# A two-layer graph and mixture-of-experts kernel: the middle LayerNorm and the first expert's gate on ScalarE, residual sums and norm weight on GpSimd, with a new order and bank table

## The chip, the cores and the metric

One Trainium2 chip, one of its cores. The time is the device time of one execution in microseconds (us), the median of several runs. The profile is of one execution of its own.

## The reference: what is computed

There are 16 graphs of 512 nodes with 256 features each, and an integer adjacency matrix of 512 x 512 for each graph. The computation is four residual steps on `x`:

```
x = x + L0_gnn(layernorm(x), adj)   # attention: leaky relu, masked softmax over 512, times values, then elu
x = x + L0_ffn(layernorm(x))        # 4 experts, top 2, silu; out_w; y = xf + out; norm_w * y / rms(y)
x = x + L1_gnn(layernorm(x), adj)   # attention that keeps the 16 largest of each row, then elu
x = x + L1_ffn(layernorm(x))        # 8 experts, top 2: fc1 (256 -> 2 x 512), silu(h1) * h2, fc2
```

The first three steps belong to one graph at a time. The last one gathers the rows of all graphs by expert.

## The kernel before

**Two stages.** The graph stage does the first three steps and the router of the fourth, graph by graph. Each finished graph scatters its normalized rows to lists by expert in DRAM. The expert stage (from 1129 us on in the profile) walks those lists in tiles of 256 rows. The change touches only the graph stage.

**A cycle.** A graph's work is cut into named steps, and each engine has its own list of them in `CYCLE`. One pass over the lists is a cycle. An entry has a lag: in cycle n an engine does the step for graph n - lag. Three graphs are in flight in three slots `u` (slot 1 lies in the space `late`, so its tiles show that name in the profile). 16 graphs take 18 cycles. Each engine runs its list strictly in order, and `run_graphs` unrolls it. The engines meet only in semaphores.

**The steps that matter here**, for a graph in layer l (0 or 1), tile t of 128 rows, half h of two tiles:

- TensorE: `xn<j>h<h>` turns normalized (or raw) rows (4 transposes), `sd0` 16 narrow products for the attention vectors, `row<l>` and then `s<l>t<t>` the attention scores in a PSUM bank, `p<l>t<t>` turns the probabilities, `attn<l>t<t>` multiplies with the values, `logits0`, `z<t>` the four experts' hidden layer (two banks), `comb`, `out` the output product, `wh` layer 1's weights, `logits1` and `choice` the router.
- VectorE: `stats` and the `bn_stats` inside `elu` and `x2` are the LayerNorm statistics. `max<l>h<h>`, `kth`, `keep<l>t<t>` are the row maxima, the 16th largest value and the masked probabilities (`keep0` reads only SBUF; `keep1` is two instructions, the second reading PSUM). `elu<l>h<h>` computes min(exp, 1) + relu - 1 + x in two instructions (L1178, L1183). `xn1h<h>` is the middle LayerNorm (L1114). `top0` ends the gates of the four experts. `g<t>` sums gate times hidden over four experts (L1214, L1216). `yh` adds the residual to the output product (L1225), `x2h<h>` applies 1/rms and the norm weight and adds to x (L1232, L1234). `top1`, `slots` end the router. `sd1` prepares `row1`.
- ScalarE: `link` converts the adjacency matrix, `exp`, `pt`, `attn` (two activations, L643 and L644), `xt`, `z<t>` (silu, L657), `xn0` and `xn3` (LayerNorms, L617), `yh` (square sums), `wh`, `row`.
- GpSimd: the power -1/2 of the variances (`stats`, `x2`), `split` (expert weights of the last step into two float16 parts: L509, L511, L515, 1024 columns each, two splits in a cycle until all 24 are done, at 762 us), `send` (8 indirect DMAs of a finished graph, L543).

A PSUM bank is given to each tile by the table `BANK_NO`. Before TensorE writes a bank it waits until its earlier use has been read.

## Time and profile before

| | |
|---|---|
| median of 3 runs | 1740.18 us (1738.85 to 1740.54) |
| the profiled execution: its own time | 1740.9 us |
| its span, first to last instruction | 1738.6 us |
| graph stage / expert stage | up to 1129 us / from 1129 us |
| busy share of the span: TensorE, VectorE, ScalarE, GpSimd | 90%, 75%, 58%, 35% |
| mean granted TensorE clock | 0.93 of full speed |

Busy means that an instruction of the engine was running. A granted clock of 1.00 is 2.4 GHz and one of 0.50 is 1.2 GHz. An engine that waits for a port inside an instruction counts as busy. "Idle before" is time in which an engine waited ahead of an instruction, with the instruction that released it.

### The profile page before, as it was taken

Reading aid. Unit: us, or ns where it says so; the run is one execution under the profiler, and the core shown is the slowest. Engines: PE = TensorE matmul, PEld = TensorE weight load, DVE = VectorE, ACT = ScalarE, POOL = GpSimd, SP = SyncE. Lnnn points to the kernel's source line nnn. Section 1 sums busy time; section 2 is a strip of 40 time slices with the busy share of each in tenths; the row PEclk is TensorE's granted clock in tenths of the full one; section 3 lists DMA queues with packets and bytes.
Section 4 is the critical chain, followed back from the end, with each engine's and each line's share of the span. In section 5 each row is a group of like instructions: output and inputs, shape, how many; then the busy total and the mean of one; then the engine's idle time right before and its main releaser. Section 6 shows DMA issues by size and latency. Waiting matters only on the chain.

```text
span 1738.6 us, 36444 instructions
## 1 busy us (share of the span) xinstructions
PE 1568.2 (90%) x10576; PEld 1187.8 (68%) x10577; DVE 1302.8 (75%) x4155; ACT 1007.8 (58%) x2144; POOL 602.3 (35%) x645
## 2 busy tenths in 40 slices
PE   5789889989989989989999986399999999999996
PEld 3466566565565565665666654289999999999996
DVE  4689899899899899889888786356666666666664
ACT  3466666667667667667666654155555555555553
POOL 1232353353353353343133122323333333333333
PEclk9889889889889889889989987699999999999998
DMA  5211221221221231222011051424344344443443
GB/s 160 73 55 50 79 92 53 76 94 55 74 93 55 74 95 54 73 80 73 14 62 38 1 207 38 112 47 64 61 68 65 61 64 63 67 66 61 64 68 46
DMA packets 91249, 121.62 MB, mean 70 GB/s; under 512 B 9619, under 2 KB 70163, under 8 KB 91030
## 3 DMA queue, kind: packets, MB, share of 16 engines
q1 hardware_dynamic: 53126, 72.49, 13.8%
q0 software_dynamic: 26848, 36.54, 12.7%
q10 hardware_dynamic: 11184, 11.48, 2.0%
q8 instruction: 45, 0.74, 0.2%
q14 instruction: 46, 0.38, 0.1%
HBM read 67.10 MB, written 53.37 MB: 69 GB/s over the span
## 4 chain that ended last, share of the span: by engine, by line
PE 80%; DVE 15%; ACT 2%; DMA 1%; issue 1%; POOL 1%; SPq 0%; POOLq 0%; DVEq 0%; ACTq 0%
PE bank L916 22%; PE bank L831 12%; PE bank L933 11%; PE bank L855 10%; PE bank L870 4%; PE bank L821 4%; PE bank L813 3%; PE bank L758 3%; DVE top L1140 2%; PE bank L852 2%; DVE top L1156 2%; PE bank L899 2%; DVE xn L1144 2%; PE bank L878 2%; DVE stage L1165 1%
## 5 line engine op out<-in xcount | busy, mean ns | idle before, releaser
L916 PE MATMUL bank<-xt,f1h 128*128 128x256 f16 x2272 | 377.8, 273 | 3.3 <-DVE xt L1316 3.3
L560 POOL DMA_INDIRECT out<-whx,tsel x142 | 221.4, 1559 | 392.3 <-ACT whx L707 314.1
L916 PE MATMUL bank<-xt,late 128*128 128x256 f16 x1136 | 310.5, 273 | 0.0
L1332 DVE SCALAR_TENSOR_TENSOR S<-bank,bsel,S 128x256 f32<-128x256 f32 x284 | 137.3, 483 | 152.6 <-ACT S L693 152.6
L916 PEld LDWEIGHTS bank<-xt,f1h 128*128 x2272 | 222.8, 98 | 30.3 <-issue 4.0
L693 ACT ACTIVATE S<-bank,bsel 128x256 f32<-128x256 f32 x284 | 134.1, 472 | 109.6 <-PE bank L916 109.4
L933 PE MATMUL bank<-f2h,xn 128*128 x1136 | 197.5, 273 | 0.0
L831 PE MATMUL bank<-whx,S 128*128 128x256 f32 x704 | 183.8, 408 | 1.2 <-ACT S L644 0.6
L707 ACT ACTIVATE whx<-whx,gsel 128x256 f32<-128x256 f32 x142 | 64.5, 501 | 167.1 <-DVE whx L1351 167.1
L933 PE MATMUL bank<-late,xn 128*128 x568 | 154.8, 273 | 0.0
L831 PEld LDWEIGHTS bank<-whx,S 128*128 128x128 f32 x704 | 139.0, 207 | 23.1 <-issue 4.1
L525 POOL TENSOR_SCALAR nmean<-mv 128x4 f32<-128x4 f32 x32 | 6.6, 205 | 379.1 <-DVE mv L1106 378.7
L855 PE MATMUL bank<-ewh,S 128*128 128x512 f16 x352 | 121.1, 385 | 0.0
L916 PEld LDWEIGHTS bank<-xt,late 128*128 x1136 | 111.5, 98 | 13.1
L933 PEld LDWEIGHTS bank<-f2h,xn 128*128 128x128 f16 x1136 | 111.2, 98 | 12.1
L1320 DVE SCALAR_TENSOR_TENSOR xn<-S,xn 128x256 f16<-128x256 f32 x284 | 117.9, 415 | 0.0
L685 ACT ACTIVATE xn<-S 128x256 f16<-128x256 f32 x284 | 116.1, 409 | 0.0
L633 ACT ACTIVATE stage<-bank,b 128x512 f32<-128x512 f32 x88 | 60.2, 684 | 67.2 <-DVE b L1150 35.9
L821 PE MATMUL bank<-ident,S 128*128 128x128 f32 x352 | 64.9, 321 | 37.6 <-DVE S L1167 33.2
L543 POOL DMA_INDIRECT rows<-pay,slot x88 | 87.0, 989 | 32.3 <-issue 25.9
L1140 DVE MAX8 top<-bank 128x8 f32<-128x512 f32 x128 | 83.3, 688 | 11.0 <-PE bank L807 10.9
L497 POOL TENSOR_SCALAR ve<-mv 128x4 f32<-128x4 f32 (+1 forms) x80 | 22.4, 280 | 195.1 <-DVE mv L1106 192.5
(274 smaller groups left out, 3595.5 us busy)
## 6 DMA issues: line engine op xcount, KB each, us to landing
pay<-rows SPq DMA_DIRECT2D x72, 265.0 KB, 2.8
adj<-in_adj SPq DMA_DIRECT2D x16, 1024.0 KB, 7.6
...
```

The source lines that it names most:

```text
L543: eng.indirect_dma_start(rows, bass.IndirectOffsetOnAxis(slot[:, u, k, t:t + 1], 0), pay[u][:, t, :], None).then_inc(s_scat[u], 16)
L560: eng.indirect_dma_start(out, bass.IndirectOffsetOnAxis(tsel[:, q, s:s + 1], 0), ys[q][:, s, :], None, compute_op=ALU.add).then_inc(s_add, 16)
L685: eng.activation(ah[v][:, c, :], av[c], ACT.Copy, scale=SX / SZ).then_inc(s_ah, 1)
L693: eng.activation(th[c], pmm[c][:, 0:SLOTS], ACT.Silu, scale=1.0 / SZ, bias=bsel[:, v, c:c + 1]).then_inc(s_th, 1)
L821: ins = eng.transpose(o[:, m * P:(m + 1) * P], S[u][:, t, m * P:(m + 1) * P], ident[:, :])
L831: ins = eng.matmul(o[:, 0:D], PT[u][:, t, m, :], val[:, m, :], start=(m == 0), stop=(m == T - 1))
L855: ins = eng.matmul(o[:, :], xh[u][:, s, c, t * P:(t + 1) * P], w[:, c, g * BANK:(g + 1) * BANK], start=False, stop=(c == KC - 1 and s == 1))
L916: ins = eng.matmul(pmm[c][:, half * SLOTS:(half + 1) * SLOTS], w[:, bass.ds(e, 1), k, f:f + P].rearrange("p e f -> p (e f)"), gxh[v][:, s, ...
L933: ins = eng.matmul(o, x[q][:, c, s * P:(s + 1) * P], w[:, bass.ds(e, 1), c, :].rearrange("p e f -> p (e f)"), start=(m == 0), stop=(m == 3 ...
L1140: did(eng.max(top[:, u, t, :], bank_of(u, ("s", l, t))[:, :]))
L1320: eng.scalar_tensor_tensor(al[v][:, c, :], av[c], SX / SZ, ah[v][:, c, :], ALU.mult, ALU.subtract).then_inc(s_al, 1)
L1332: eng.scalar_tensor_tensor(av[c], pmm[c][:, SLOTS:2 * SLOTS], bsel[:, v, HC + c:HC + c + 1], th[c], ALU.add, ALU.mult).then_inc(s_av, 1)
```

## The change

Five steps change their engine or form, and the order and the bank table are new.

1. `xn1` moves from VectorE (one tensor_scalar for each tile) to ScalarE (one activation for each tile, with `shift` as bias). GpSimd makes `shift` for it: two more small instructions for each half.
2. `elu`: new GpSimd steps `res<l>h<h>` compute relu - 1 and add x (two instructions of 128x512). VectorE's `elu` is one instruction, min(exp, 1) plus that sum, and waits for `s_res`.
3. `z` / `g`: ScalarE multiplies the first expert's hidden tile with its gate behind the two silus of each tile. It waits for the gates (`s_dif`). VectorE's `g` sums the other three, and begins only when both silus of the tile and that product are done.
4. `x2`: new GpSimd steps `nw<h>` multiply y with the norm weight (one instruction of 128x512). VectorE's `x2` is then one instruction for each tile, and needs no separate addition.
5. In the new order `row1`, `attn0t1` to `attn0t3`, `p0t2`, `p0t3`, `elu0h0`, `keep0t3` and `sd1` stand at the head of the lists with a lag that is larger by one. `wh0` to `wh3` stand together before `attn0t0` at the end of TensorE's list. On GpSimd `send` ends the cycle, `res0h0` is first of the next, and the two splits stand behind `res1h1`.

Some setup semaphores are merged into one counter `s_cent`, with the same waits. The diff, cut to its core:

```diff
     "tensor": order("""
-        0: xn0h0 2: s1t0 s1t1 1: attn0t3 2: s1t2 s1t3 0: xn0h1 sd0 2: p1t0 p1t1 attn1t0 0: row0 2: p1t2 attn1t1 p1t3 attn1t2
-        0: s0t0 s0t1 1: xn1h0 xn1h1 2: attn1t3 1: logits0 z0 z1 z2 combh0 2: xn3h0 1: z3 2: xn3h1 0: s0t2 s0t3 1: combh1 outh0
-        2: logits1 1: outh1 0: p0t0 p0t1 2: choice 0: attn0t0 p0t2 1: xn2h0 0: attn0t1 1: xn2h1 wh0 wh1 wh2 0: p0t3 1: wh3 0:
-        attn0t2 1: row1"""),
+        2: row1 s1t0 s1t1 0: xn0h0 1: p0t2 attn0t1 2: s1t2 s1t3 1: p0t3 attn0t2 attn0t3 0: xn0h1 sd0 2: p1t0 p1t1 attn1t0 p1t2
+        1: xn1h0 2: attn1t1 p1t3 attn1t2 1: xn1h1 2: attn1t3 1: logits0 z0 z1 0: row0 1: z2 combh0 z3 0: s0t0 s0t1 2: xn3h0
+        xn3h1 0: s0t2 s0t3 2: logits1 1: combh1 outh0 outh1 0: p0t0 p0t1 2: choice 1: xn2h0 xn2h1 wh0 wh1 wh2 wh3 0: attn0t0"""),
     "vector": order("""
-        0: stats0 2: max1h0 kth0 max1h1 kth1 keep1t0 keep1t1 0: sd0 2: keep1t2 keep1t3 1: stats1h0 elu0h1 stats1h1 xn1h0 xn1h1
-        xl1h0 xl1h1 0: max0h0 1: logits0 2: elu1h0 1: top0 g0 g1 2: elu1h1 1: g2 g3 0: max0h1 keep0t0 2: stats3 1: yh0 0:
-        keep0t1 2: logits1 0: keep0t2 1: yh1 x2h0 x2h1 2: top1 1: stats2 2: slots 0: keep0t3 elu0h0 1: sd1"""),
+        1: keep0t3 2: sd1 0: stats0 2: max1h0 kth0 max1h1 1: elu0h0 2: kth1 1: stats1h0 2: keep1t0 keep1t1 keep1t2 1: elu0h1
+        stats1h1 2: keep1t3 1: xl1h0 0: sd0 1: xl1h1 logits0 2: elu1h0 elu1h1 1: top0 2: stats3 1: g0 g1 g2 0: max0h0 1: g3 0:
+        max0h1 2: logits1 1: yh0 0: keep0t0 1: yh1 0: keep0t1 1: x2h0 x2h1 stats2 0: keep0t2 2: top1 slots"""),
     "scalar": order("""
-        1: attn0t2 0: link 2: exp1t0 exp1t1 0: xt0h0 xt0h1 xn0 1: attn0t3 2: exp1t2 pt1t0 exp1t3 pt1t1 attn1t0 pt1t2 0: row0
-        2: attn1t1 pt1t3 attn1t2 1: xh1h0 xh1h1 2: attn1t3 0: exp0t0 1: top0 z0 z1 z2 2: xt3h0 1: z3 2: xt3h1 1: combh0 0:
-        exp0t1 1: combh1 yh0 0: exp0t2 exp0t3 pt0t0 1: yh1 0: pt0t1 2: xn3 1: xt2h0 2: top1 store 0: attn0t0 pt0t2 1: xt2h1 0:
-        attn0t1 1: wh0 wh1 0: pt0t3 1: wh2 wh3 row1"""),
+        2: wh1 wh2 wh3 row1 1: pt0t1 0: link 1: attn0t0 pt0t2 attn0t1 pt0t3 2: exp1t0 exp1t1 1: attn0t2 0: xt0h0 xt0h1 1:
+        attn0t3 2: exp1t2 pt1t0 exp1t3 1: xn1h0 2: pt1t1 attn1t0 pt1t2 1: xh1h0 2: attn1t1 1: xn1h1 2: pt1t3 1: xh1h1 0: xn0
+        2: attn1t2 attn1t3 1: top0 z0 z1 z2 0: row0 1: z3 combh0 2: xt3h0 xt3h1 0: exp0t0 1: combh1 0: exp0t1 1: yh0 0: exp0t2
+        1: yh1 2: xn3 1: xt2h0 2: top1 store 1: xt2h1 0: exp0t3 pt0t0 1: wh0"""),
     "gpsimd": order("""
-        0: stats0 1: split1 stats1h0 stats1h1 0: split0 2: stats3 1: x2h0 x2h1 stats2 2: send"""),
+        1: res0h0 0: stats0 1: stats1h0 res0h1 stats1h1 2: res1h0 res1h1 0: split0 2: stats3 0: split1 1: nw0 x2h0 nw1 x2h1
+        stats2 2: send"""),
 }
...
 BANK_NO = dict(zip(BANKS, map(int, """
-    1 3 3 2 3 5 6 0 2 6 7 1 5 4 5 0 0 4 6 4 0 3 1 0 6 3 6 7 4 7
-    1 6 6 2 0 6 2 3 7 4 5 6 7 2 1 7 5 7 2 7 2 4 3""".split())))
+    3 5 0 2 6 5 1 3 2 5 0 7 5 0 0 6 3 7 7 0 6 5 1 4 3 1 6 7 0 4
+    2 6 4 0 1 4 2 2 2 1 7 4 5 2 1 5 2 5 4 1 3 0 7""".split())))
 HELD = {}
...
-                    if j in (0, 3):
-                        st.did(eng.tensor_scalar(nmean[:, u, :], mv[:, u, :, 0], -1.0, 0.0, ALU.mult, ALU.add))
+                    if j != 2:
+                        st.did(eng.tensor_scalar(nmean[:, u, v], mv[:, u, v, 0], -1.0, 0.0, ALU.mult, ALU.add))
                     rsqrt(rstd[:, u, v], mv[:, u, v, 1], v, 1.0, LN_EPS, s_rstd[u])
-                    if j in (0, 3):
+                    if j != 2:
                         eng.wait_ge(s_rstd[u], at(i, 5, n + 1))
-                        eng.tensor_tensor(shift[:, u, :], nmean[:, u, :], rstd[:, u, :], ALU.mult).then_inc(s_shift[u], 1)
+                        eng.tensor_tensor(shift[:, u, v], nmean[:, u, v], rstd[:, u, v], ALU.mult).then_inc(s_shift[u], 1)
+                elif name.startswith("res"):
+                    l, h = int(name[3]), int(name[-1])
+                    v = slice(2 * h, 2 * h + 2)
+                    eng.wait_ge(s_relu[u], at(i, 2 * T, l * T + 2 * h + 2))
+                    r = S[u][:, v, D:2 * D]
+                    st.did(eng.tensor_scalar(r, r, 1.0, -1.0, ALU.mult, ALU.add))
+                    st.wait()
+                    if l:
+                        eng.wait_ge(s_xr[u], at(i, 3 * H, XR_FIRST + H + h + 1))
+                    eng.tensor_tensor(r, r, (xr[u] if l else xin[u])[:, v, :], ALU.add).then_inc(s_res[u], 1)
+                elif name.startswith("nw"):
+                    h = int(name[-1])
+                    v = slice(2 * h, 2 * h + 2)
+                    if u == 0 and i == 0 and h == 0:
+                        eng.wait_ge(s_const, 16 * 8)
+                    eng.wait_ge(s_y[u], at(i, H, h + 1))
+                    eng.tensor_tensor(S[u][:, v, D:2 * D], comb[u][:, v, :], nw[:, :].unsqueeze(1).to_broadcast([P, 2, D]), ALU.mult).then_inc(s_res[u], 1)
...
+                elif name.startswith("xn1"):
+                    h = int(name[-1])
+                    eng.wait_ge(s_shift[u], at(i, 4, h + 2))
+                    if u == 0 and i == 0 and h == 0:
+                        eng.wait_ge(s_bst, 48)
+                    for t in (2 * h, 2 * h + 1):
+                        eng.activation(xn[u][:, t, :], xr[u][:, t, :], ACT.Identity, scale=rstd[:, u, t:t + 1],
+                                       bias=shift[:, u, t:t + 1]).then_inc(s_xn1[u], 1)
...
                         b = filled(("z", t, g))
                         eng.activation(staging(("z", t, g)), b[:, :], ACT.Silu, scale=1.0 / SZ).then_inc(s_hid[u], 1)
+                    eng.wait_ge(s_dif[u], at(i, 3, 2))
+                    eng.wait_ge(s_hid[u], at(i, 3 * T, 3 * t + 1))
+                    eng.activation(comb[u][:, t, :], stage_of(u, ("z", t, 0))[:, 0:D], ACT.Copy, scale=gate0[:, u, t, 0:1]).then_inc(s_hid[u], 1)
...
-                elif name.startswith("xn1"):
-                    h = int(name[-1])
-                    eng.wait_ge(s_rstd[u], at(i, 5, h + 2))
-                    if u == 0 and i == 0 and h == 0:
-                        eng.wait_ge(s_bst, 48)
-                    for t in (2 * h, 2 * h + 1):
-                        eng.tensor_scalar(xn[u][:, t, :], xr[u][:, t, :], mv[:, u, t, 0:1], rstd[:, u, t:t + 1],
-                                          ALU.subtract, ALU.mult).then_inc(s_xn1[u], 1)
...
                     v = slice(2 * h, 2 * h + 2)
-                    r = S[u][:, v, D:2 * D]
-                    did(eng.scalar_tensor_tensor(r, S[u][:, v, 0:D], 1.0, r, ALU.min, ALU.add))
-                    wait()
+                    eng.wait_ge(s_res[u], at(i, 3 * H, 2 * l * H + h + 1))
                     if l == 0:
 
                         eng.wait_ge(s_store[u], at(i, 16, 16))
-                    eng.scalar_tensor_tensor(xr[u][:, v, :], r, -1.0, (xr[u] if l else xin[u])[:, v, :], ALU.add, ALU.add).then_inc(s_xr[u], 1)
+                    eng.scalar_tensor_tensor(xr[u][:, v, :], S[u][:, v, 0:D], 1.0, S[u][:, v, D:2 * D], ALU.min, ALU.add).then_inc(s_xr[u], 1)
                     eng.wait_ge(s_xr[u], at(i, 3 * H, XR_FIRST + 2 * l * H + h + 1))
                     half_stats(xr[u], h)
...
-                    did(gates_end(0, gate0[:, u, :, :], 1.0))
+                    gates_end(0, gate0[:, u, :, :], 1.0).then_inc(s_dif[u], 1)
                 elif name[0] == "g":
 
                     t = int(name[1:])
                     o = comb[u][:, t, :]
-                    for ex in range(E0):
-                        gt = gate0[:, u, t, ex:ex + 1]
+                    for ex in range(1, E0):
                         hid = staged(("z", t, ex // 2))[:, (ex % 2) * D:(ex % 2 + 1) * D]
-                        if ex % 2 == 0:
-                            eng.wait_ge(s_hid[u], at(i, 2 * T, 2 * t + ex // 2 + 1))
-                        if ex == 2:
+                        if ex == 1:
+                            eng.wait_ge(s_hid[u], at(i, 3 * T, 3 * t + 3))
+                        elif ex == 2:
+                            eng.wait_ge(s_hid[u], at(i, 3 * T, 3 * t + 3))
                             eng.wait_ge(s_used[u], at(i, 2 * T, USED_FIRST + 2 * t + 1))
                         else:
                             wait()
-                        if ex == 0:
-                            ins = eng.tensor_scalar(o, hid, gt, 0.0, ALU.mult, ALU.add)
-                        else:
-                            ins = eng.scalar_tensor_tensor(o, hid, gt, o, ALU.mult, ALU.add)
+                        ins = eng.scalar_tensor_tensor(o, hid, gate0[:, u, t, ex:ex + 1], o, ALU.mult, ALU.add)
...
                     eng.wait_ge(s_rr[u], at(i, H, h + 1))
+                    eng.wait_ge(s_res[u], at(i, 3 * H, H + h + 1))
                     for t in (2 * h, 2 * h + 1):
-                        did(eng.scalar_tensor_tensor(comb[u][:, t, :], comb[u][:, t, :], rr[:, u, t:t + 1], nw[:, :], ALU.mult, ALU.mult))
-                    wait()
-                    eng.tensor_tensor(xr[u][:, v, :], xr[u][:, v, :], comb[u][:, v, :], ALU.add).then_inc(s_xr[u], 1)
+                        ins = eng.scalar_tensor_tensor(xr[u][:, t, :], S[u][:, t, D:2 * D], rr[:, u, t:t + 1], xr[u][:, t, :], ALU.mult, ALU.add)
+                    ins.then_inc(s_xr[u], 1)
```

## Rows read from the trace of the kernel before

**Rows 1.** Busy time by engine in one cycle (clock, DMA share, GB/s last)

```profile
688.00:752.70 64.70, 59.43 (x323) 40.09 (x322) 58.13 (x190) 43.08 (x86) 25.51 (x33) 0.92 0.23 75
```

**Rows 2.** Timeline of ScalarE: table loads ahead of `z0` in cycles 1, 13 and 16

```profile
68.65 1.28 ACT L657 ACT_TABLE_LOAD   x1
...
844.88 1.28 ACT L657 ACT_TABLE_LOAD   x1
...
1035.65 1.28 ACT L657 ACT_TABLE_LOAD   x1
```

**Rows 3.** Chain that ended last, in order of time: start us, us, what

```profile
637.64 1.12 PE bank L821 x4
...
686.88 0.59 ACT drow L621
...
688.26 1.35 DVE top L1140 x2
...
695.49 0.60 DVE mrow L1145
...
696.31 0.89 DVE b L1149
...
698.52 1.44 DVE stage L1165 x2
...
702.18 1.12 PE bank L821 x4
...
707.07 1.73 PE bank L831 x8
708.80 0.44 PE bank L821 x4
```

**Rows 4.** TensorE's timeline, then a stretch by engine, while VectorE works on the maxima

```profile
695.16 3.48 PE L784 MATMUL bank<-urw,xt 128*128 128x2 f32 x16 [2.62 <-ACT xt L590]
700.88 1.09 PE L821 MATMUL bank<-ident,S 128*128 128x128 f32 x4 [2.23 <-DVE S L1167]
...
697.00:701.00 4.00, 1.77 (x9) 1.71 (x10) 3.96 (x8) 1.07 (x4) 2.30 (x2) 0.50 0.16 26
```

**Rows 5.** Single lines of VectorE, 100 to 1000 us: duration ns min/median/max

```profile
L1114 DVE TENSOR_SCALAR xn<-xr,mv,rstd x36: 380/407/1180, 190.0 to 964.5; 128x256 f32<-128x256 f32 x36
...
L1178 DVE SCALAR_TENSOR_TENSOR S<-S x36: 657/677/686, 134.7 to 960.6; 128x512 f32<-128x512 f32 x36
...
L1214 DVE TENSOR_SCALAR whx<-stage,gate x18: 334/346/353, 202.6 to 982.3; 128x256 f32<-128x256 f32 x18
...
L1049 DVE BATCH_NORM_STATS2 stats<-xr x106: 407/419/430, 136.2 to 998.5; 128x6 f32<-128x256 f32 x106
...
L1149 DVE TENSOR_TENSOR b<-whx,mx x18: 161/161/1978, 108.6 to 887.3; 128x2 f32<-128x2 f32 x18
...
L1165 DVE SCALAR_TENSOR_TENSOR stage<-stage,S x36: 672/680/2607, 116.2 to 894.0; 128x512 f32<-128x512 f32 x36
```

**Rows 6.** ScalarE's timeline: one LayerNorm of four tiles

```profile
695.10 2.08 ACT L617 ACTIVATE whx<-xin,shift,rstd 128x256 f32<-128x256 f32 x4
```

**Rows 7.** GpSimd's timeline: first and last of 8 sends, then two pieces of a split

```profile
683.13 1.08 POOL L543 DMA_INDIRECT rows<-pay,slot  x1 [0.18 <-issue]
...
692.19 0.96 POOL L543 DMA_INDIRECT rows<-pay,slot  x1 [0.30 <-issue]
...
695.03 1.05 POOL L509 TENSOR_SCALAR late<-late 128x1024 f32<-128x1024 f32 x1
...
697.27 2.12 POOL L515 TENSOR_TENSOR late<-late,f1h 128x1024 f16<-128x1024 f32 x1
```

**Rows 8.** VectorE's timeline: `yh1`, then `x2h0`

```profile
739.48 0.69 DVE L1225 TENSOR_TENSOR late<-bank,late 128x512 f32<-128x512 f32 x1
740.09 0.87 DVE L1232 SCALAR_TENSOR_TENSOR late<-late,rr,nw 128x256 f32<-128x256 f32 x2
740.99 0.69 DVE L1234 TENSOR_TENSOR late<-late 128x512 f32<-128x512 f32 x1
```

More of the change, by code:

```diff
@@ L721, in attention_vectors @@
             def attention_vectors(o, o1):
-                for l, wa, loaded in ((0, w0a, s_first), (1, w1a, s_gwl)):
+                for l, wa, loaded in ((0, w0a, s_c0), (1, w1a, s_gwl)):
                     eng.wait_ge(loaded, 16 * (4 - l))
@@ L977, in attention_vectors @@
                 wait()
-                eng.sem_inc(s_u2, 1)
-                eng.sem_inc(s_urw, 1)
+                eng.sem_inc(s_cent, 1)
+                eng.sem_inc(s_cent, 1)
             def layer1_mean(o):
```

48 lines of the change are left out of this document (24 added, 24 removed).

## Prediction, made before the changed kernel ran

> **What bounds the kernel now.** I read the busy time by engine first, to see whether any engine is full. In one cycle of the graph stage TensorE is busy for 59.4 of 64.7 us and VectorE for 58.1, ScalarE for 43.1 and GpSimd for 25.5, at a mean clock of 0.92 [rows 1]. Two engines near full, neither quite: the order decides. Next the cycle's length. From cycle 1 to 13 it is (844.88 - 68.65) / 12 = 64.7 us, and from 13 to 16, when the weight splits are done, (1035.65 - 844.88) / 3 = 63.6 [rows 2]. The splits are GpSimd work off the chain, and still something of them shows.
>
> The chain of work says what the 64.7 consist of [rows 3]. It runs in a loop. From 688.26 to 702.13 it is on VectorE: `max1h0` starts when `s1t1` is in its bank, then `kth0`, `max1h1`, `kth1`, `keep1t0`, `keep1t1`. These 13.9 us are 11.85 of work and 2.05 of waits inside three instructions that normally are short: 0.60 for 0.08 of new progress, 0.89 for 0.16, 1.44 for 0.62. Each of them overlaps a piece of a split on GpSimd: L509 to 696.08 and L515 to 699.39 [rows 7]. Then the chain is on TensorE from `p1t1` (637.64 in the cycle before) to the next `s1t1` (688.26), 50.6 us, of which 0.65 wait for ScalarE's `drow` [rows 3].
>
> While VectorE has the chain TensorE has too little to do. It waits 2.6 us for `xt` ahead of `sd0` and 2.2 ahead of `p1t0`, and the granted clock falls to 0.50, which is 1.2 GHz [rows 4]. On the chain this costs little: the first transposes and product after it take about 1.3 us longer than the same ones at full clock (1.12 for 4 transposes beside 0.44) [rows 3]. So TensorE's work between `p1t1` and the next `s1t1` is 50.6 - 0.65 - 1.3 = 48.7 us.
>
> **The change part by part.** On VectorE, per graph: `xn1` gives up four instructions of 0.4, 1.6 us. `elu` loses four of 0.68, 2.7. `g` loses four of 0.35, 1.4 [rows 5]. `x2` loses two additions of 0.69, 1.4 [rows 8]. In all 7.1 us of 58.1. Before, none of these but a small part lay in the loop's VectorE stretch, so the relief is not taken off the cycle as it stands. It is worth what the new order makes of it.
>
> On ScalarE come four LayerNorm tiles at 0.52 [rows 6] and four gate products, not in the trace: from 0.35 (VectorE's tensor_scalar on the same tile [rows 5]) to 0.52. I take 0.5, together 4.1 us, which makes 47 of 64.7. This lies beside TensorE's 14 us of `z`. It is not the bound.
>
> On GpSimd, per graph: four `res`, each a multiply and an addition over 512 columns, and two `nw`, one multiplication. The 1024-wide rows give 1.05 and 2.12 [rows 7]. I take half for half the columns: 1.6 for a `res`, 1.06 for an `nw`, 8.5 us together. The bounds are that half and the full rows, 3.2 and 2.1. With the existing 25.5 GpSimd is at 34 of 64.7, not full, but its pieces stop VectorE. L1149 takes 0.16 in the median and up to 1.98, L1165 0.68 and up to 2.61, while the maxima over PSUM banks are never stretched. So a VectorE instruction that reads only SBUF waits for the end of GpSimd's piece. The Trainium skill ("SBUF — State Buffer", Who interferes with whom) has the same as an exclusive lock of a port pair, held for the whole instruction. By that rule an `nw` could cost VectorE its full length each time; by the row it costs what is left of it when VectorE arrives.
>
> Now the new loop, walked from `s1t1` again.
>
> 1. VectorE from `s1t1` to `keep1t1`. The old six steps, 11.85. `elu0h0` (one instruction of 0.68, two statistics of 0.42) and `stats1h0` (two of about 0.16) now stand between them: 1.5 + 0.3 [rows 5]. 13.65 us.
> 2. Locks in this stretch. The splits are gone from it (2.05 before). `res0h0` and `res0h1` stand there now. `res0h0` is behind the send, whose 8 pieces take 683.13 to 693.15 = 10.0 us [rows 7]. `slots` ends about 1.6 us before the cycle's head, so `res0h0` ends about 10.4 into the cycle, where `elu0h0` wants it at 10.2 to 10.7: just hidden. Any microsecond more on GpSimd would hold `elu0h0` and, behind it in VectorE's queue, `kth1`, `stats1h0` and the `keep1`. For the locks I take half a us for each `res`, 1.0; bounds 0 and 3.2.
> 3. TensorE from `p1t1` to the next `s1t1`. Five steps leave it for the shadow of step 1: `xn0h0`, `p0t2`, `p0t3` (0.44 each) and `attn0t1`, `attn0t2` (1.73 each) [rows 3], 4.8 us. 48.7 - 4.8 = 43.9. `drow` stays, 0.65.
> 4. A new wait at the tail. Before, `attn0t0` and `attn0t1` filled the time between `outh1` and the `wh`. Now they are behind. After `outh1`: `yh1` 0.7, `keep0t1` 0.9, two instructions of `x2h0` 0.9 (0.87 [rows 8]), statistics 0.8, `x2h1` 0.9, and the turn 0.4 make 4.6 us to the first `wh`; ScalarE's `xn3` (2.1 [rows 6]) ends inside. TensorE has 4 short turns and `choice` to fill this, 2.1 us. 2.5 us idle. Bounds 1 and 3.5.
> 5. In the tail `nw1` starts with `keep0t1` and holds up `x2h0`: 0.85 (0 to 1.06).
> 6. At the very end of the cycle VectorE's `keep0t2`, `top1`, `slots`, `keep0t3`, `sd1` reach `row1` about 0.3 us after TensorE does.
> 7. In the middle: ScalarE waits for the gates before the second tile's silus, and `split0` right behind `res1h1` locks against `elu1h1`, `top0` and `g0`. `g1` and with it `combh0` come 0.65 late (0 to 2). The second split falls on `g2`, where VectorE has 2 us to spare.
>
> Sum: 13.65 + 1.0 + 0.65 + 43.9 + 2.5 + 0.85 + 0.3 + 0.65 = 63.5 us. For the clock I add nothing; bounds 0 and the 1.3 us of now, since the waits at `sd0`, `p1t0` and `p1t1` are then some 0.7, 1.4 and 0.9 instead of 2.6 and 2.2.
>
> Per cycle this is 1.2 us less than 64.7, over 12 cycles 14.4. In the three without splits 0.65 falls away, 62.85 beside 63.6: 2.2 less. In the last two graphs' chains nothing hides `res` and the longer way of `xn1` over GpSimd and ScalarE: 2 us more (0 to 5). 1740.9 - 14.4 - 2.2 + 2.0 = 1726.3 us. The profiled execution is 0.7 above the median of the runs, so the time is 1725.6, about **1726 us**.
>
> **The rivals.** *Full relief.* The waits in 4 and 7 are my reading of two lists, and they stand or fall with tenths of a microsecond; with VectorE 7 us less loaded an order exists in which the `x2` chain runs early. Without locks, the wait in 7 and 1.0 of the tail the loop is 60.0; at 61, 3.7 us less per cycle in 12 cycles and 2.6 in three, 1690 us. For it: VectorE's load falls to 51, TensorE's own work is 48.7 + 5.6 = 54.3. Against: both chains must then meet without loss.
>
> *The locks eat it, and it is slower.* One mechanism: GpSimd's ten large pieces against VectorE's SBUF-only instructions. If `res` and `nw` in steps 2 and 5 block for most of their length, 3.4 of the 5.3 us in place of 1.85, or the additions cost nearer to the full rows, the loop gains 2 to 3 us. At 66 us: 1.3 more per cycle in 12 and 2 in three, 2 at the end, 1764 us. It decides from 1.2 us of extra lock per cycle. For it: the splits' 8.4 us of pieces cost 2.05 us in one stretch alone. Against: the cycles without splits are only 1.1 us shorter on the mean. The Trainium skill ("Perfetto Trace Analysis", Optimizing Scalar/DVE Operations) says of this kind of move that because the two share an SBUF port, offloading between them "might not help". By that rule this rival is the outcome.
>
> *No effect.* The tail's new wait gives back just what `elu0h0` and the shorter TensorE part win: 64.5 to 65 us, within 0.2%, 1740 us.
>
> **How the numbers follow.** Forecast (62.6 to 64.4 us per cycle; its own range 1712 to 1736) 0.40, full relief 0.20, no effect 0.14, locks 0.26. A measurement of this kernel can tell about 0.2%, 3.5 us, from no change. Faster 0.60, same 0.14, slower 0.26. The range that leaves out 2 in 10 cuts the two outer cases: 1687 to 1758.
>
> **What would show it.** Table loads ahead of `z0` 63.5 us apart with splits, 62.9 without. VectorE busy at 51 to 54 per cycle, and no stretched instruction among the maxima, but some at `keep1` and `x2`. Step 2: GpSimd's `res` pieces at 0.5 and 1.1. Step 4: TensorE idle 2 to 3 us between `outh1` and `wh0`, released by the additions of `x2`. Step 3: `attn0t1` to `attn0t3` in the shadow of the maxima, and the clock there not at 0.50. It is wrong if the additions on GpSimd take 2 us, if `elu0h0` waits for `res0h0`, or if the clock falls somewhere else.

## The result, and the profile after

The changed kernel takes 1811.87 us, the median of 4 runs (1809.25 to 1816.95), beside 1740.1 us before (1738.85 to 1740.54, 4 runs). The ratio is 1.0419, 95% interval 1.0406 to 1.0431. It is slower by 72 us where 14 us faster was forecast, and far above the range.

The table loads ahead of `z0` again give the length of a cycle [rows 2]. These are those of cycles 1, 12 and 16 after:

```profile
64.69 1.28 ACT L682 ACT_TABLE_LOAD   x1
...
845.28 1.28 ACT L682 ACT_TABLE_LOAD   x1
...
1105.22 1.28 ACT L682 ACT_TABLE_LOAD   x1
```

With the splits a cycle is (845.28 - 64.69) / 11 = 71.0 us, without them (1105.22 - 845.28) / 4 = 65.0. Counted over the same cycles it was 64.9 and 63.2 before. 11 x 6.1 + 4 x 1.8 = 74 us, which is about the whole loss. Most of it lies in the cycles with the splits (GpSimd's cutting of the expert weights into float16 parts, two in a cycle until all 24 are done).

Busy time by engine in two cycles after, the first with splits, the second without (it answers to [rows 1]; columns as there), then short stretches of each:

```profile
604.30:675.96 71.66, 63.69 (x321) 40.57 (x323) 56.52 (x176) 45.98 (x95) 38.39 (x46) 0.88 0.22 67
903.00:970.00 67.00, 62.61 (x319) 40.63 (x321) 50.71 (x175) 45.78 (x93) 29.24 (x40) 0.87 0.15 48
...
616.00:620.00 4.00, 3.72 (x22) 3.28 (x22) 3.89 (x11) 2.40 (x6) 3.34 (x6) 0.61 0.00 0
620.00:624.00 4.00, 4.00 (x14) 3.17 (x14) 3.86 (x11) 2.39 (x6) 0.82 (x3) 0.54 0.02 4
...
644.00:648.00 4.00, 3.55 (x10) 1.54 (x11) 3.86 (x4) 0.44 (x1) 3.64 (x3) 0.52 0.04 14
648.00:652.00 4.00, 3.85 (x10) 1.01 (x9) 1.01 (x1) 1.00 (x2) 0.73 (x1) 0.62 0.32 88
...
656.00:660.00 4.00, 4.00 (x19) 2.65 (x19) 3.33 (x24) 2.78 (x5) 0.00 (x0) 0.73 0.50 131
660.00:664.00 4.00, 3.98 (x14) 2.21 (x12) 1.30 (x3) 1.80 (x6) 1.67 (x2) 0.84 0.00 0
...
932.00:936.00 4.00, 3.34 (x8) 1.56 (x6) 0.64 (x4) 1.51 (x4) 1.94 (x3) 0.50 0.00 0
936.00:940.00 4.00, 3.34 (x26) 2.89 (x26) 3.90 (x11) 3.29 (x9) 2.62 (x3) 0.50 0.00 0
```

VectorE is busy for less, 56.5 instead of 58.1 us with the splits. But TensorE is busy for 63.7 us with the same instructions that took 59.4 before, at a mean clock of 0.88 instead of 0.92, and it waits for 8.0 us instead of 5.3. Of the 7.0 us that this cycle is longer, 4.3 are slower work and 2.7 are waits. The slower work is the clock: what a stretch loses is its busy time times what its clock lacks to 1.00, and summed in steps of about 1 us this gives 8.2 us in this cycle and 3.9 in the one of [rows 1]. The difference is the 4.3 us.

GpSimd's groups of instructions after, over the whole run (count, busy us, mean ns of one, idle before):

```profile
L546 POOL TENSOR_TENSOR S<-whx,nw 128x512 f32<-128x512 f32 x22 | 33.4, 1518 | 157.5 <-DVE whx L1240 157.5
...
L535 POOL TENSOR_SCALAR S<-S 128x512 f32<-128x512 f32 x44 | 31.1, 707 | 68.9 <-ACT S L669 68.6
...
L539 POOL TENSOR_TENSOR S<-S,xin 128x512 f32<-128x512 f32 x22 | 27.9, 1270 | 1.8
```

A `res` takes 0.71 + 1.27 = 2.0 us and an `nw` 1.5, where 1.6 and 1.06 were forecast as half of the 1024-wide rows.

The middle of the cycle is where the order breaks. The timelines of GpSimd, VectorE, ScalarE and TensorE after (start, length, what; in brackets idle before and releaser):

```profile
633.05 1.13 POOL L535 TENSOR_SCALAR late<-late 128x512 f32<-128x512 f32 x1 [3.74 <-ACT late L669]
634.26 1.27 POOL L539 TENSOR_TENSOR late<-late 128x512 f32<-128x512 f32 x1
635.50 1.04 POOL L509 TENSOR_SCALAR late<-late 128x1024 f32<-128x1024 f32 x1
636.61 1.37 POOL L511 CAST f1h<-late 128x1024 f16<-128x1024 f32 x1
638.06 2.12 POOL L515 TENSOR_TENSOR late<-late,f1h 128x1024 f16<-128x1024 f32 x1
...
635.63 1.45 DVE L1201 SCALAR_TENSOR_TENSOR late<-late 128x512 f32<-128x512 f32 x1 [1.14 <-POOL late L539]
637.12 0.75 DVE L1077 BATCH_NORM_STATS2 stats<-late 128x6 f32<-128x256 f32 x2
...
638.25 1.96 DVE L1110 TENSOR_TENSOR w<-e,w 128x4 f32<-128x4 f32 x1
...
642.80 1.59 DVE L1231 SCALAR_TENSOR_TENSOR whx<-xin,gate,whx 128x256 f32<-128x256 f32 x3
644.31 4.70 DVE L1231 SCALAR_TENSOR_TENSOR whx<-stage,gate,whx 128x256 f32<-128x256 f32 x3
652.13 1.34 DVE L1160 MAX8 top<-bank 128x8 f32<-128x512 f32 x2 [3.12 <-PE bank L835]
...
640.72 0.51 ACT L685 ACTIVATE whx<-stage,gate 128x256 f32<-128x256 f32 x1 [5.27 <-DVE gate L1114]
...
644.45 1.11 PE L786 MATMUL bank<-ident,whx 128*128 128x128 f32 x4 [2.49 <-DVE whx L1231]
```

Read from the top. `elu1h1` waits 1.14 us for the sum of `res1h1`, and is itself stretched by the split that begins at 635.50. `top0` stands behind it in VectorE's queue. Its product of four columns starts with L515 and takes 1.96 us for 0.16. ScalarE has waited 5.27 us for these gates. `g1` (642.80) is late, and TensorE waits 2.49 us for it. Then `g2` meets the second split, whose pieces lie from 644.21 to 648.72: three sums take 4.70 us for 1.6. Nobody is held up by that: VectorE then stands idle for 3.12 us until TensorE has made the next scores. Behind TensorE's wait the clock is at 0.52 and 0.62 (1.2 GHz for most of the 8 us), so `z3` goes at about half speed.

This is no chance of one cycle. TensorE's waits for `g1` over the whole run after (us in all, times, longest), ahead of the first turn of its result:

```profile
PE bank L786 <- DVE whx L1231: 15.9, 7, 2.5
...
PE bank L786 <- DVE late L1231: 9.9, 4, 2.5
```

These 11 waits all lie in cycles with splits. There the product L1110 takes 1.95 us each time from cycle 2 on, and 0.16 in the cycles without. `elu1h1`'s wait of about 1.1 us for the sum stands in nearly all cycles, of both kinds.

Two rows of TensorE's tail in the same cycle, output products of four matmuls that take 1.13 at full clock:

```profile
657.44 1.74 PE L898 MATMUL bank<-ow,xt 128*128 128x256 f32 x4
...
659.43 2.01 PE L898 MATMUL bank<-ow,xt 128*128 128x256 f32 x4
```

They stand behind the narrow `logits1` (16 matmuls of 8 columns). In the cycle without splits the clock is at 0.50 from 928 to 944 round the same steps. That cycle is the longest of the four without splits; over all four the mean clock is 0.94.

### The profile page after: what moved, and what is told of

Its sections match the earlier page's. It is cut to its first block, busy times and chain, and to the rows that moved or that the text cites. A ratio compares the mean times of both kernels' runs of the same rounds, so it can differ in the third digit from the quotient of the medians.

```text
span 1809.8 us, 36638 instructions
## 1 busy us (share of the span) xinstructions
PE 1606.3 (89%) x10544; PEld 1189.7 (66%) x10577; DVE 1250.6 (69%) x3931; ACT 1059.1 (59%) x2272; POOL 809.8 (45%) x869
## 4 chain that ended last, share of the span: by engine, by line
PE 62%; DVE 23%; issue 7%; POOL 5%; ACT 2%; DMA 1%; SPq 0%; POOLq 0%; DVEq 0%; ACTq 0%
PE bank L944 21%; PE bank L961 10%; PE bank L883 6%; PE bank L898 5%; PE bank L859 4%; PE bank L841 3%; PE bank L786 3%; DVE top L1160 2%; DVE top L1176 2%; DVE stats L1077 2%; PE bank L906 2%; PE bank L927 2%; DVE xn L1164 2%; DVE stage L1185 2%; PE bank L835 2%
## 5 line engine op out<-in xcount | busy, mean ns | idle before, releaser
L859 PE MATMUL bank<-whx,S 128*128 128x256 f32 x704 | 179.7, 404 | 10.0 <-ACT S L663 8.9
L735 ACT ACTIVATE whx<-whx,gsel 128x256 f32<-128x256 f32 x142 | 64.5, 500 | 167.1 <-DVE whx L1366 167.1
L883 PE MATMUL bank<-ewh,S 128*128 128x512 f16 x352 | 126.7, 402 | 0.0
L546 POOL TENSOR_TENSOR S<-whx,nw 128x512 f32<-128x512 f32 x22 | 33.4, 1518 | 157.5 <-DVE whx L1240 157.5
L859 PE MATMUL bank<-late 128*128 128x256 f32 x320 | 81.5, 403 | 3.9 <-ACT late L663 3.9
L849 PEld LDWEIGHTS bank<-ident,S 128*128 128x128 f32 x352 | 45.8, 161 | 47.5 <-DVE S L1187 23.9
```

What stands on the lines that cost most here:

```text
L849: ins = eng.transpose(o[:, m * P:(m + 1) * P], S[u][:, t, m * P:(m + 1) * P], ident[:, :])
L859: ins = eng.matmul(o[:, 0:D], PT[u][:, t, m, :], val[:, m, :], start=(m == 0), stop=(m == T - 1))
L883: ins = eng.matmul(o[:, :], xh[u][:, s, c, t * P:(t + 1) * P], w[:, c, g * BANK:(g + 1) * BANK], start=False, stop=(c == KC - 1 and s == 1))
```

## The experiments

Length of a cycle in each kernel, from the table loads ahead of `z0` in cycles 1, 12 and 16, beside its time and ratio to the kernel before. None leaves anything of the computation out; the two `warm` kernels make spare products besides. Each ratio is to runs of before that were taken beside that kernel. The last column comes from one execution of each kernel.

| kernel | median us | ratio, 95% interval | cycle with / without splits |
|---|---|---|---|
| before | 1740.1 | | 64.9 / 63.2 |
| after | 1811.9 | 1.0419 (1.0406 to 1.0431) | 71.0 / 65.0 |
| xn1_only_old_order | 1737.5 | 1.000 (0.999 to 1.0009) | 65.0 / 63.5 |
| gate_only_old_order | 1775.2 | 1.0195 (1.0166 to 1.0224) | 68.0 / 64.5 |
| scalar_old_order | 1777.5 | 1.0237 (1.0215 to 1.0259) | 67.1 / 65.6 |
| gpsimd_only_old_order | 1800.2 | 1.0358 (1.034 to 1.0375) | 69.6 / 64.1 |
| gpsimd_only_cut | 1824.4 | 1.0497 (1.0479 to 1.0515) | 70.7 / 66.1 |
| new_ops_old_order | 1841.7 | 1.0572 (1.0536 to 1.0607) | 72.6 / 65.1 |
| old_ops_new_order | 1840.0 | 1.0584 (1.0566 to 1.0602) | 71.9 / 69.0 |
| scalar_parts_only | 1802.2 | 1.0373 (1.0343 to 1.0403) | 69.2 / 68.2 |
| gate_back | 1823.7 | 1.0497 (1.0472 to 1.0522) | 71.4 / 65.1 |
| split_head | 1790.0 | 1.0289 (1.0269 to 1.0309) | 68.3 / 64.8 |
| split_gap | 1794.3 | 1.0315 (1.0285 to 1.0345) | 69.4 / 65.2 |
| chunk_after | 1803.1 | 1.0384 (1.0353 to 1.0416) | 69.0 / 67.6 |
| after_cut | 1835.9 | 1.0566 (1.0526 to 1.0607) | 70.7 / 67.8 |
| warm_after | 1780.2 | 1.0242 (1.0209 to 1.0275) | 67.7 / 66.1 |
| warm_before | 1753.1 | 1.0079 (1.006 to 1.0099) | 66.0 / 64.4 |
| logits_late | 1811.6 | 1.0414 (1.037 to 1.0459) | 69.5 / 66.1 (its run of 1796 us) |
| chunk_before | 1730.0 | 0.9951 (0.9933 to 0.997) | 64.3 / 63.3 |
| chunk8_before | 1725.8 | 0.9926 (0.9909 to 0.9943) | 63.9 / 64.3 |

**Order against parts.** The order, bank table and lists of after with the instructions of before, and the reverse.

```diff
 old_ops_new_order (GpSimd's list, against the one of after; xn1 on VectorE behind stats1h1):
-        1: res0h0 0: stats0 1: stats1h0 res0h1 stats1h1 2: res1h0 res1h1 0: split0 2: stats3 0: split1 1: nw0 x2h0 nw1 x2h1
+        0: stats0 1: stats1h0 stats1h1 0: split0 2: stats3 0: split1 1: x2h0 x2h1 stats2 2: send"""),
 new_ops_old_order (lists of before, and on GpSimd):
+        0: stats0 1: res0h1 split1 stats1h0 stats1h1 2: res1h0 res1h1 0: split0 2: stats3 1: nw0 x2h0 nw1 x2h1 stats2 0: res0h0 2: send
```

> The kernel before with the new order and the new bank table alone; xn1 on VectorE behind stats1h1, no res, no nw, four experts on VectorE, and the splits in their new places. If the order carries the loss (theories 1 and 3): at least as slow as the changed kernel, 1800 to 1840, since VectorE has its 7 us again. If the moved operations carry it (theory 2, or longer GpSimd pieces): about the kernel before, 1735 to 1760.

> The changed kernel's operations in the order and with the bank table of before; res and nw are put where their inputs are ready (res0h1 ahead of the first split, res1 behind stats1h1, res0h0 ahead of the send, nw ahead of each x2). If the order carries the loss: at or below the kernel before, 1700 to 1745. If the moved operations carry it: 1780 to 1815.

Each half alone costs about 100 us, and together they cost 72. The first came out as expected of an order that carries the loss. The second lies above both of its expectations: the parts alone cost more than was thought possible. So the new order needs the relief of VectorE, but doesn't turn it into a gain. In a cycle of `old_ops_new_order` TensorE waits 3.58 us for `g1`, and 0.88, 0.71 and 1.64 us at the tail: the waits are those of after and longer, although GpSimd has no sums to make.

**Which part, in the order of before.** The middle LayerNorm alone, the gate product alone, both, and GpSimd's sums and products alone.

```diff
 gate_only_old_order, ScalarE behind the second silu:
+                    eng.wait_ge(s_dif[u], at(i, 3, 2))
+                    eng.activation(comb[u][:, t, :], stage_of(u, ("z", t, 0))[:, 0:D], ACT.Copy, scale=gate0[:, u, t, 0:1])
 xn1_only_old_order, lists:
-        VectorE: ... elu0h1 stats1h1 xn1h0 xn1h1 xl1h0 ...
+        VectorE: ... elu0h1 stats1h1 xl1h0 ...   ScalarE: ... pt1t3 1: xn1h0 xn1h1 2: attn1t2 ...
```

> The kernel before, its order, bank table and GpSimd list, with only the two parts that move to ScalarE (middle LayerNorm, first expert's gate). If these parts are harmless and the order and GpSimd's parts carry the loss: 1730 to 1750. If the gate product on ScalarE, whose wait stands ahead of the second tile's silus, is itself a loss in that order: 1760 to 1800.

> The order, the bank table, GpSimd's list and the middle LayerNorm of the kernel before, and one of the new parts alone: the first expert's gate product on ScalarE behind the second silu. All parts on ScalarE together cost 2.3% in this order. Theory A (the longer way of g): the last tile's way from the silu to its sum is then 0.5 + 0.51 + three sums of 0.5 = 2.7 us instead of 1.6, and TensorE's combination waits for it: 1.1 us in each of 15 cycles, 17 us, and up to twice that with the clock: 1757 to 1777 us. Theory B (the middle LayerNorm is what costs; the gate product lies beside TensorE's z): within 5 us of the kernel before, 1735 to 1745 us.

> The kernel before with the middle LayerNorm alone on ScalarE (GpSimd's shifts for it are the four-column product after the root), the rest as before. Theory A (the longer way of g carries the loss): 1738 to 1755 us, the small loss coming from the one more step between the statistics and xn1. Theory B (the middle LayerNorm carries it, because VectorE no longer makes xn1 at once and TensorE's turns of it come late): 1765 to 1780 us.

> The kernel before with the residual sums and the norm weight's product on GpSimd alone, in the same order of the other engines. Theory A (what lies next to a GpSimd piece is stretched, and with the splits the pieces come late): cycles without splits 64.5 to 66, with splits 69 to 72, 1800 to 1830 us; slower than both single parts on ScalarE. Theory B (only the parts on ScalarE cost, as the new order gains 3.2 us from GpSimd's parts in cycles without splits): 1725 to 1750 us.

By the ratios, the middle LayerNorm costs nothing that can be measured, the gate product 34 us, and GpSimd's parts 62 us. These make 96 us, and all three together gave 100. The two on ScalarE together gave 41. So in this order the costs about add up. Each single part landed where the theory had it that the gate product and GpSimd's sums cost and the middle LayerNorm doesn't.

The gate product, seen in one cycle of its kernel: ScalarE's last product of a graph, VectorE's sums, the turn of `combh1`, and the output product behind it.

```profile
555.57 1.60 DVE L1233 SCALAR_TENSOR_TENSOR late<-late,gate 128x256 f32<-128x256 f32 x3 [2.53 <-ACT late L677]
...
557.23 0.66 PE L778 MATMUL bank<-ident,late 128*128 128x128 f32 x4 [1.11 <-DVE late L1233]
...
558.12 2.08 PE L890 MATMUL bank<-ow,late 128*128 128x256 f32 x4
```

Two stretches right behind it, by engine as above:

```profile
560.00:564.00 4.00, 4.00 (x15) 3.29 (x14) 1.40 (x4) 0.71 (x3) 1.60 (x4) 0.50 0.00 0
564.00:568.00 4.00, 4.00 (x15) 2.92 (x14) 2.12 (x20) 2.50 (x6) 0.89 (x2) 0.50 0.02 4
```

VectorE can't begin with the tile's sums until ScalarE has made the product, and then has three to make. Before it had two left to make behind the last silu, 1.00 us, and TensorE's matmul waited about 0.1 us for them (731.84 in that trace), here 1.11 in each cycle. That alone would be some 15 us in 15 cycles. In this cycle the clock is then at 0.50 for 10 us, and the cycle takes 72.0 us, while in others of the same kernel the same 1.1 us of waiting (694.1 to 695.2) was followed by full clock, and the cycle took 66.6. So the rest of the 34 us is at least in part the clock, which makes a small wait dear in some cycles and not in others.

GpSimd's parts alone, in one cycle with splits: GpSimd's pieces, then VectorE's small instructions for `sd0`, which take 0.17 each without company, and the wait of `elu0h0` for `res0h0`.

```profile
608.44 1.27 POOL L539 TENSOR_TENSOR S<-S,xin 128x512 f32<-128x512 f32 x1
609.68 1.05 POOL L509 TENSOR_SCALAR late<-late 128x1024 f32<-128x1024 f32 x1
...
608.63 1.11 DVE L1144 CAST dpart<-sd0c 128x4 bf16<-128x4 f32 x1
609.78 0.96 DVE L1146 TENSOR_TENSOR drest<-sd0c,dpart 128x4 f32<-128x4 f32 x1
...
592.38 0.69 DVE L1198 SCALAR_TENSOR_TENSOR xr<-S 128x512 f32<-128x512 f32 x1 [1.72 <-POOL S L539]
```

Each VectorE instruction ends where a GpSimd piece ends: 609.74 and 609.71, 610.74 and 610.73. `elu0h0` waits these 1.7 us for its sum in every cycle from the third on, with splits and without. Busy VectorE is 62.0 us in this cycle, more than before, although it has four us less to do.

**The place of the splits.** In after, back at the head of GpSimd's list, and into its pause behind `g3`.

```diff
 split_head:
-        1: res0h0 0: stats0 1: stats1h0 res0h1 stats1h1 2: res1h0 res1h1 0: split0 2: stats3 0: split1 1: nw0 ...
+        1: res0h0 0: stats0 1: split1 stats1h0 res0h1 stats1h1 0: split0 2: res1h0 res1h1 stats3 1: nw0 ...
 split_gap:
+        1: res0h0 0: stats0 1: split1 stats1h0 res0h1 stats1h1 2: res1h0 res1h1 stats3 1: gap 0: split0 1: nw0 ...
+                elif name == "gap":  # waits until g3 is done
```

> The changed kernel with one edit: GpSimd's two weight splits stand again at the head of its list (behind stats0 and behind stats1h1), not behind res1h1 and stats3. Theory 1, the place of the splits: in the trace after, cycles with splits last 71.0 us and those without 65.0; the pieces stretch the gates (L1110, 1.96 us for 0.16) and the sum of tile 2 (4.70 for 1.5). Away from there, 11 cycles lose 4 to 5 us each: 1757 to 1768 us. Theory 2, the gate product on ScalarE makes the middle slow whatever GpSimd does: under 10 us, 1802 to 1812. Theory 3, the order of the tail: the same, 1802 to 1812.

> The changed kernel; on GpSimd the first split of a cycle waits until g3 is done (so it lies where GpSimd stood idle for 13.5 us), and the second is at the head behind stats0, as before. Theory 1 (the pieces hold up the gates and the sums): the middle is free of them, one split at the head costs 1 to 2 us: cycles of 66.0 to 67.0 instead of 71.0, 1755 to 1770. Rival, two splits anywhere cost the changed kernel the 3.3 us that they cost at the head: 1785 to 1795.

The place is worth 22 and 18 us of the 72. That is less than the first theory expected of either (1757 to 1768 and 1755 to 1770 us), and neither removes the loss.

**GpSimd's parts or the gate taken back from after.**

```diff
 scalar_parts_only: GpSimd's list without res and nw, elu and x2 as before
 gate_back: z and g as before, everything else as after
```

> The changed kernel without its GpSimd parts: elu and x2 are whole on VectorE again (two instructions and one addition more each), no res, no nw; the middle LayerNorm and the gate product stay on ScalarE, the order and bank table are the new ones. If moving the sums to GpSimd pays although its pieces lock: slower than the changed kernel, 1825 to 1840. If GpSimd's longer additions (1.27 and 1.5 us instead of 1.06) and their waits ahead of the power steps lose more than 4.1 us of VectorE work save: 1780 to 1805.

> The changed kernel with only the first expert's gate back on VectorE (four experts summed there, no product on ScalarE). Theory 1, the place of the splits: VectorE's gates and sums stay stretched and combh0 still waits for g1, so little moves, 1795 to 1812. Theory 2, ScalarE's wait of 5.3 us ahead of the first product (its silus of tile 1 stand behind it) is what delays the middle: 1750 to 1770. Theory 3, the tail: 1805 to 1820, since VectorE has 1.4 us more.

In the new order GpSimd's parts lose 8 us by the ratios. The cycles say a gain of 3.2 us without splits (68.2 to 65.0) and a loss of 1.8 with them (69.2 to 71.0), but four cycles of one execution are little for the first of these (see below, on `chunk_after`). The gate product, a loss of 34 us in the old order, is a gain of 14 us here: the same move has another sign in another order. `gate_back` lies above all three of its expectations, which had at most 1820 us. What turns the sign isn't shown.

**The clock.** Spare matmuls of 512 columns at TensorE's waits, 25 of them in a cycle of after and 18 in one of before (ten at `sd0`, eight at `p1t0`).

```diff
+                    for _ in range(n):
+                        eng.matmul(o[:, :], ewh[:, 0, 0:P], ewh[:, 0, 0:BANK], start=True, stop=True)
```

> The changed kernel with spare matmuls (128x512 float16, overwritten by the real ones in the same bank) that fill TensorE's waits ahead of sd0, p1t0, p1t1, combh0, p0t0, p0t1 and xn2. Theory 4, the clock: in the traces after the granted clock is 0.50 for 8 to 16 us around the output products, on the chain. If idle time brings it down, the fillers keep it at 1.00 and the cycles without splits fall from 65.0 to 62 to 63.5; 1765 to 1790. If the waits alone are the loss and the clock costs nothing: 1810 to 1830, as the fillers add up to 1 us per cycle.

> The kernel before with spare matmuls that fill TensorE's two waits ahead of sd0 and p1t0. There the clock at 0.50 costs 1.3 us of chain per cycle by my reading. If so: 1718 to 1730. If the clock is off the chain there: 1738 to 1750.

In after the mean clock of the run rises to 0.956 and the time falls by 32 us, though the products take time themselves. The stretches with splits and without, first in after, then with the spare products (the clock is the third number from the end):

```profile
133.00:700.00 567.00, 504.12 (x2515) 324.16 (x2529) 442.25 (x1390) 362.86 (x733) 309.18 (x368) 0.88 0.22 68
845.28:1105.22 259.94, 234.79 (x1261) 152.99 (x1270) 203.18 (x692) 180.45 (x365) 119.20 (x158) 0.94 0.19 66
```

```profile
133.00:700.00 567.00, 521.82 (x2836) 326.82 (x2852) 472.30 (x1468) 381.18 (x775) 326.06 (x383) 0.97 0.24 72
845.28:1105.22 259.94, 241.42 (x1298) 153.26 (x1306) 195.01 (x644) 169.84 (x348) 112.47 (x152) 0.95 0.18 62
```

With splits the clock had much to give back, and 3.3 of the 6.1 us of a cycle came back. Without splits it had little, and a cycle became 1.1 longer, where 62 to 63.5 us had been expected.

In before the edit doesn't do what it was meant to do. The spare products stand behind the waits, not in them:

```profile
700.30 2.33 PE L757 MATMUL bank<-ewh 128*128 128x512 f16 x10 [2.52 <-ACT xt L590]
...
706.66 3.59 PE L757 MATMUL bank<-ewh 128*128 128x512 f16 x8 [2.35 <-DVE S L1179]
```

TensorE idles for 2.52 and 2.35 us ahead of them as it did before, since their bank isn't free earlier, and the eight then stand on the chain with their whole 3.59 us. So the loss of 14 us, outside both expectations, can come from their own length. What raising the clock would be worth in before stays untested.

**Later logits.** `logits1` behind `outh1`, so that no narrow product stands ahead of the output products.

```diff
-        xn3h1 0: s0t2 s0t3 2: logits1 1: combh1 outh0 outh1 0: p0t0 p0t1 2: choice 1: xn2h0 ...
+        xn3h1 0: s0t2 s0t3 1: combh1 outh0 outh1 2: logits1 0: p0t0 p0t1 1: xn2h0 ... wh3 2: choice ...
```

> The changed kernel with logits1 behind outh1 on TensorE and behind stats2 on VectorE, choice behind wh3, top1 on ScalarE behind exp0t3: the 16 narrow products then fill the wait of the tail and no longer stand ahead of the output products. If the order of the tail carries part of the loss (waits of 0.88, 0.72, 0.91 us and 8 to 16 us at half clock around the output products): 1 to 3 us less per cycle, 1765 to 1797. If the loss lies only in the splits and the head: 1805 to 1825.

No effect on the median. One execution was at 1796 us, with a mean clock of 0.934 where the others had 0.918 to 0.923. Its trace still has dips of the clock, for instance from 600 to 607, 627 to 634 and 648 to 652, so they aren't gone with the narrow products.

**The length of GpSimd's pieces.** Each of a split's three pieces cut into 4 of 256 columns, in before and after; into 8 of 128, in before. Then everything large on GpSimd cut to 128 columns, in `gpsimd_only_old_order` (`gpsimd_only_cut`) and in after (`after_cut`).

```diff
+                    parts = [slice(c * 128, (c + 1) * 128) for c in range(8)]
+                    for c in parts:
+                        st.did(eng.tensor_scalar(w[:, c], w[:, c], SW, 0.0, ALU.mult, ALU.add))
 ... the copy and the difference alike; in the last two kernels res and nw in 4 pieces too
```

> The kernel before with the same cut. Of its 2.05 us of lock per cycle about 1.2 go if the length of a piece decides: 1722 to 1730. Otherwise 1738 to 1750.

> The changed kernel with each of a split's three pieces cut into four of 256 columns (same arithmetic). Theory 1, a VectorE instruction waits for the end of GpSimd's current piece: the longest wait falls from 2.1 us to about 0.5, so the gate wait (1.96) and the stretched sum (4.70 for 1.5) shrink and the cycles with splits fall from 71.0 to 67 to 69, 1770 to 1790. If VectorE is slowed in proportion to GpSimd's total busy time: unchanged or slower, 1808 to 1825.

> The kernel before with the weight splits cut into 8 pieces of 128 columns instead of one of 1024 (4 pieces of 256 columns gave 0.9951). Theory A (a VectorE instruction is held for what is left of GpSimd's piece): the stretch per hit falls again, 0.5 us to 0.25, but the splits take 24 instructions each with a fixed part, so a little below or the same as with 4 pieces, 1722 to 1733 us. Theory B (the gain with 4 pieces was a chance place of the splits): anything from 1730 to 1750 us, without a shorter longest instruction of VectorE's L1149 and L1165.

> The kernel before with the residual sums and the norm weight's product on GpSimd (that alone gave 1.0358: 69.6 us a cycle with the splits, 64.1 without), and now every large GpSimd piece cut to 128 columns: the splits in 8, the sums and the products in 4. Theory A (VectorE is held for what is left of a piece, so the length of the pieces is the price): most of the 5.5 us that the splits and the sums cost together goes away, 65 to 67 us a cycle with splits, 1750 to 1775 us, although GpSimd is busy for longer. Theory B (GpSimd comes too late with the sums behind a split, whatever its pieces): cutting makes the list longer, so 69.5 us or more with splits, 1800 to 1825 us.

> The kernel after with every large GpSimd piece cut to 128 columns in the same way (splits in four pieces of 256 columns alone gave 1.0384). Theory A: the cutting of the sums and products takes some more of the locks at the cycle's head and tail, 66.5 to 68.5 us with splits, 1775 to 1800 us; still slower than before by the longer way of g and by the new order. Theory B (GpSimd's sums are late, not long): 1803 to 1825 us.

VectorE's L1149 and L1165 of before are L1155 and L1171 in the kernel with 8 pieces (ns, min/median/max; 1978 and 2607 were the longest before [rows 5]):

```profile
L1155 DVE TENSOR_TENSOR b<-whx,mx x22: 160/161/349, 106.4 to 1071.5; 128x2 f32<-128x2 f32 x22
...
L1171 DVE SCALAR_TENSOR_TENSOR stage<-stage,S x44: 671/681/991, 113.0 to 1077.5; 128x512 f32<-128x512 f32 x44
```

The longest stretch falls from 1.8 and 1.9 us to 0.19 and 0.31, about one piece (0.30 to 0.45 us). GpSimd is busy for 326 us instead of 251 in the stretch from 134 to 780, and the kernel is still faster: 9 us with 4 pieces and 13 with 8, both as expected of a wait for the end of the piece. It is the fastest of all here. Nobody waits soon for a split, so its longer way is free.

In after the cut to 4 pieces takes 6 us off (1.0384 for 1.0419, intervals that overlap), where 22 to 42 were expected. The cycles with splits fall from 71.0 to 69.0, as expected. But those without splits last 67.6 us instead of 65.0, although they hold the same instructions in the same order. `chunk8_before` has the same oddity, 64.3 for 63.2. So the last column of the table can differ by 1 to 3 us in its second number without any cause in the code of those cycles, and no reading here should rest on that number alone.

With the sums and products cut too, both kernels became slower, by 24 and 26 us, against the first theory. `after_cut` is slower even than the second one had it. What VectorE waited for in all in `gpsimd_only_old_order`, then in `gpsimd_only_cut`, two of the three slots (us in total, times, longest):

```profile
DVE xr L1198 <- POOL S L539: 25.5, 12, 5.9
```

```profile
DVE xn L1151 <- POOL rstd L499: 53.6, 19, 7.1
...
DVE xr L1218 <- POOL S L551: 43.4, 13, 7.2
```

VectorE's `xn1` now waits 53.6 us for the roots (9.4 uncut) and its `elu` 43.4 us instead of 25.5. GpSimd works its list in order: what makes the splits and sums longer makes the sums and the roots behind them late. So length hurts by holding VectorE up, and also through GpSimd's queue, and cutting trades one for the other. In these two kernels the splits and the sums were cut at once, so how the loss divides between them isn't shown. `chunk_after`, with only the splits cut, and in 4, had no loss: it is the cut sums, or the finer cut of the splits, that hurts.

## Why the prediction was wrong

**The relief of VectorE.** Only in part. 7.1 us of instructions left it, but its busy time fell by 1.6 us in a cycle with splits (58.1 to 56.5) and by 2.9 without (53.6 to 50.7). 51 to 54 had been forecast. In the cycle with splits what was left is stretched by some 8 us: 2.7 by the new pieces (L1167, L1185, `x2h0`), and 5.7 by the splits at their new place (`elu1h1` 0.8, the product L1110 1.8, `g2` 3.1). Before, the stretches in the maxima were 2.05.

**Steps 1 and 2, VectorE at the head.** Right. From 604.72 to 619.01 are 14.3 us, against 13.65 + 1.0. `res0h0` ends at 613.24, 0.2 us before `elu0h0` starts, and one lock of 1.04 us lies in the stretch.

**Step 3, TensorE from `p1t1` to the next `s1t1`.** This is the term that failed. 43.9 us were put down. From 619.07 to 676.34 are 57.3 us, of which 6.1 are waits (2.49, 0.88, 0.72, 0.91, 1.08), so 51.2 us are work. The error of 7.3 us is the sentence "For the clock I add nothing; bounds 0 and the 1.3". Summed over this stretch as above (busy time times what the clock lacks), the clock costs 7.3 us: about 2.3 until 624, 3.2 from 644 to 651 and 1.7 from 657 to 662. The work itself is then 43.9 us, just as forecast. The waits of before stood in VectorE's shadow, and the same sum over TensorE's part of the chain, 637.64 to 688.26, gives 1.5 us there. The new order has waits between steps on the path, and behind them the clock is low where TensorE has the chain: `attn1t0` behind `p1t0` and `p1t1` (3.6 us for 1.9 and a little), `z3`, two output products.

**Steps 4 to 6, the tail.** The mechanism is right. 0.88 + 0.72 + 0.91 = 2.5 us of idle time ahead of `wh0` were predicted as 2.5, but these 2.5 already hold the stretch of `x2h0` by `nw1` (1.59 us for 0.9), for which step 5 had put 0.85 on top. So the two terms together were 0.85 too high. The wait for `drow` is 1.08, against 0.65 + 0.3.

**Step 7, the middle.** Mechanism right, size wrong: 0.65 us (0 to 2) against 2.49 in this cycle. The second split does fall on `g2`, where there is room as predicted: its 3.1 us cost the path nothing. The delay stands ahead of the gates: `elu1h1` waits 1.14 us for its sum, which the step didn't have at all, is stretched by 0.8, and the product L1110 is stretched by 1.8, nearly the whole of the piece L515. These are 3.7 us, of which 2.49 reach TensorE. That `res` takes 2.0 us instead of 1.6 makes part of it. The longer way of `g` (silu, product, three sums) was described but not summed. It costs 34 us in the old order, but here taking it back made the kernel slower, so it isn't what this order loses by.

**The sum.** 14.3 + 51.2 + 2.5 + 1.1 + 2.5 = 71.6 us, against 63.5. Of the 8.1 us of error the clock has 7.3 and step 7 has 1.8. So the failed step is the clock's term in step 3, which was put at nothing. Steps 1 and 2 and the tail lie together 1.1 us on the other side. Without the clock's 7.3 us the sum would be 64.3, just under the 64.7 of before.

**What a VectorE instruction waits for.** The prediction had it that one that reads only SBUF waits for the end of GpSimd's piece. That is too wide. `bn_stats` reads only SBUF, and of 256 none took more than 0.43 us after; the pair at 637.12 ran at its usual 0.75 us inside L511. The instruction `max` on SBUF (L1176) was never stretched either, 0.70 us at most.

**The rivals.** The locks rival was the side on which it fell, with 26% and 1764 us. Its price of 1.3 us per cycle was that of the locks alone, without what the clock adds behind the waits that they make. The page's rule ("Perfetto Trace Analysis", "Optimizing Scalar/DVE Operations" in the Trainium skill, that offloading between the two "might not help") came out: GpSimd's parts alone cost 62 us in the old order and 8 in the new. Two things stay open. Where a dip lies within a cycle wasn't found; the same wait had it in one cycle and not in another. And of the 72 us the spare products gave back 32; the waits on TensorE's path that remain, and the order that makes them, were seen but not taken away by any kernel here.
